# Weight loads of a transformer layer moved from the SyncE and GpSimd DMA queues to ScalarE's queue

### What does this kernel compute?

```python
def weight_quant(w):
    s = 1.0 / clip(mean(abs(w)), 1e-5)
    return clip(round(w * s), -1.0, 1.0) / s

xn = layernorm(x)                                  # x: [8, 2048, 2048] f32
qkv = quant(xn) @ wqkv.T                           # 16 heads, 4 kv heads, head size 128, rope
a = softmax(causal(q @ k.T / sqrt(128))) @ v
s = quant(rmsnorm(a)) @ wo.T
h = silu(quant(xn) @ weight_quant(w_gate).T) * (quant(xn) @ weight_quant(w_up).T)   # 8192 wide
g = silu(quant(rmsnorm(h)) @ weight_quant(w_down).T)
out = x + s * g
```

### What does the change do?

All loads of weight pieces, in both passes, go to ScalarE's queue, where they alternated between SyncE's and GpSimd's; all stores of rounded pieces go to GpSimd's queue, where they alternated as well. In the feed-forward stage the loads of the up weight, and every second load of the down weight, move from GpSimd's queue to ScalarE's. ScalarE's queue gets two DMA semaphores, and the rule by which a ScalarE instruction waits for the one before it takes no account of DMA entries. Two buffers of the first stage are given back after the qkv projection instead of before it, and `wacc` has 64 columns instead of 128.

```diff
--- before.py
+++ after.py
@@ -31,8 +31,10 @@
 ENGS = ("sync", "gpsimd", "tensor", "vector", "scalar")
 SEM_OF = {"sync": "sd", "gpsimd": "sg", "tensor": "st", "vector": "sv", "scalar": "ss"}
 DMA_SEMS = {"sync": ["da0", "da1", "da2", "da3"],
-            "gpsimd": ["ga0", "ga1", "ga2", "ga3"]}
-ALL_SEMS = ["st", "sv", "ss", "sd", "sg"] + DMA_SEMS["sync"] + DMA_SEMS["gpsimd"]
+            "gpsimd": ["ga0", "ga1", "ga2", "ga3"],
+            "scalar": ["ca0", "ca1"]}
+ALL_SEMS = (["st", "sv", "ss", "sd", "sg"] + DMA_SEMS["sync"]
+            + DMA_SEMS["gpsimd"] + DMA_SEMS["scalar"])
 
 
 class Arena:
@@ -70,7 +72,7 @@
         self.nc = nc
         self.ops = {e: [] for e in ENGS}
         self.cnt = {s_: 0 for s_ in ALL_SEMS}
-        self.rr = {"sync": 0, "gpsimd": 0}
+        self.rr = {"sync": 0, "gpsimd": 0, "scalar": 0}
         self.maxw = {e: {} for e in ENGS}
 
     def _waits(self, eng, waits):
@@ -131,7 +133,7 @@
                             e.nop().then_inc(sems[tok[0]], incn)
                         else:
                             inst.then_inc(sems[tok[0]], incn)
-                        if chain:
+                        if chain and incn == 1:
                             prev = tok[1]
                     elif drain:
                         e.drain()
@@ -219,7 +221,7 @@
     dvec = nc.alloc_sbuf_tensor("dvec", [128, 1], F32)
     omd = nc.alloc_sbuf_tensor("omd", [128, 1], F32)
     wsc = nc.alloc_sbuf_tensor("wsc", [128, 8], F32)
-    wacc = nc.alloc_sbuf_tensor("wacc", [128, 128], F32)
+    wacc = nc.alloc_sbuf_tensor("wacc", [128, 64], F32)
     wtot = nc.alloc_sbuf_tensor("wtot", [128, 1], F32)
 
     AB = Arena(nc, "ab", BF16, 69632)
@@ -343,7 +345,7 @@
         wsrc = wT.rearrange("(c p) n -> c p n", p=128)
         for i in range(npieces):
             ch, pc = divmod(i, npieces_per_chunk)
-            tok_d = p.dma(("sync", "gpsimd")[i % 2], AF.ap(wb_off + (i % 2) * WP, WP),
+            tok_d = p.dma("scalar", AF.ap(wb_off + (i % 2) * WP, WP),
                           wsrc[ch][:, pc * WP:(pc + 1) * WP],
                           waits=[red_tok[i % 2]] + (bar_w1 if i < 2 else []))
             red_tok[i % 2] = p.do("vector", lambda e, i=i: e.reduce_sum(
@@ -381,7 +383,7 @@
         out_tok = [None, None]
         for i in range(npieces):
             ch, pc = divmod(i, npieces_per_chunk)
-            tok_d = p.dma(("sync", "gpsimd")[i % 2], AF.ap(wb2 + (i % 2) * WP, WP),
+            tok_d = p.dma("scalar", AF.ap(wb2 + (i % 2) * WP, WP),
                           wsrc[ch][:, pc * WP:(pc + 1) * WP],
                           waits=[use_tok[i % 2]] + ((bar_w2 + [tv3]) if i < 2 else []))
             sap = wsc.ap()[:, col_s:col_s + 1]
@@ -395,7 +397,7 @@
             use_tok[i % 2] = tvq = p.do("vector", lambda e, i=i: e.scalar_tensor_tensor(
                 AB.ap(too + (i % 2) * WP, WP), AB.ap(t1o, WP), -1.0, AB.ap(t2o, WP),
                 ALU.add, ALU.add), inc=True)
-            out_tok[i % 2] = p.dma(("gpsimd", "sync")[i % 2], tdst[ch][:, pc * WP:(pc + 1) * WP],
+            out_tok[i % 2] = p.dma("gpsimd", tdst[ch][:, pc * WP:(pc + 1) * WP],
                                    AB.ap(too + (i % 2) * WP, WP), waits=[tvq])
             yield
         AF.give(wb2, 2 * WP)
@@ -540,7 +542,6 @@
     if phases >= 2:
         vtok_off = AB.take(NT * 516)
         wkb_off = AB.take(2 * NF * 512)
-        AF.give(xt_off, 2 * 2048); AF.give(y1_off, 2048)
         qev_off = AF.take(2 * 512)
         ta_off = AF.take(256)
         tb_off = AF.take(256)
@@ -635,6 +636,7 @@
                         p1_last.append(stage_tok)
         AB.give(wkb_off, 2 * NF * 512)
         AF.give(qev_off, 2 * 512); AF.give(ta_off, 256); AF.give(tb_off, 256)
+        AF.give(xt_off, 2 * 2048); AF.give(y1_off, 2048)
         AB.give(rq_off, 2 * 512); AB.give(stage_off, 4 * 2048)
         AB.give(qxf_off, NT * 2048)
 
@@ -892,7 +894,7 @@
                         .rearrange("(c p) n -> p c n", p=128),
                         waits=[wgt_tok[0]] + (tern_done + p2_last if Q == 0 and ob == 0 else [])))
                     tok_u.append(p.dma(
-                        "gpsimd", AB.t.ap()[:, wu_off + hf * 8 * 512:wu_off + (hf + 1) * 8 * 512]
+                        "scalar", AB.t.ap()[:, wu_off + hf * 8 * 512:wu_off + (hf + 1) * 8 * 512]
                         .rearrange("p (c n) -> p c n", n=512),
                         tu_d[hf * 1024:(hf + 1) * 1024, ob * 512:(ob + 1) * 512]
                         .rearrange("(c p) n -> p c n", p=128),
@@ -1044,7 +1046,7 @@
                 dmm_last = [None] * 4
                 for sl in range(4):
                     buf = wg_off if sl % 2 == 0 else wu_off
-                    tok_td = p.dma(("sync", "gpsimd")[sl % 2],
+                    tok_td = p.dma(("sync", "scalar")[sl % 2],
                                    AB.t.ap()[:, buf:buf + NF * 512]
                                    .rearrange("p (c n) -> p c n", n=512),
                                    td_d[sl * 2048:(sl + 1) * 2048, ob * 512:(ob + 1) * 512]
```

### What did one profiled run look like?

The page is one execution under the profiler, slowest core; times in us unless marked ns, Lnnn a source line. Parts: engine busy times, 40 slices in busy tenths (PEclk is TensorE's granted clock), DMA queues, the critical chain, the costliest instruction groups (busy, mean ns, idle before and its releaser), DMA issues.

```text
span 10762.7 us, 63905 instructions; the slowest of 8 cores (10690.4 to 10762.7 us)
## 1 busy us (share of the span) xinstructions
PE 4482.1 (42%) x19597; PEld 1984.7 (18%) x19950; DVE 3609.5 (34%) x5307; ACT 755.4 (7%) x722; POOL 360.7 (3%) x530
## 2 busy tenths in 40 slices
PE   1144441003111121223111468566855687378828
PEld 0011110001010010111000223223322333133313
DVE  6633335433454423443333300430034002600070
ACT  1000000000010000110000200100010001000100
POOL 0000000000000000000000000000000000000000
PEclk9977775556555555556555689778986898589959
DMA  1200126333353233443323043124321433043304
GB/s 50 63 16 16 32 57 218 120 124 73 125 203 129 83 106 114 162 145 75 109 98 111 4 117 125 63 71 149 111 92 44 144 125 110 20 152 125 122 4 149
DMA packets 414625, 1064.06 MB, mean 99 GB/s; under 512 B 17619, under 2 KB 275667, under 8 KB 358867
## 3 DMA queue, kind: packets, MB, share of 16 engines
q0 software_dynamic: 148448, 545.82, 16.7%
q1 hardware_dynamic: 265844, 514.14, 14.6%
HBM read 963.94 MB, written 144.70 MB: 103 GB/s over the span
## 4 chain that ended last, share of the span: by engine, by line
PE 36%; DVE 26%; DMA 25%; issue 7%; ACT 3%; DVEq 1%; POOL 1%; SPq 1%; ACTq 0%; POOLq 0%
PE quad L1058 8%; PE quad L914 7%; PE quad L906 7%; DMA ab<-tu 5%; DMA af<-wgT 4%; PE quad L575 4%; DVE ab L395 4%; DMA af<-wdT 4%; DMA af<-wuT 4%; ACT ab L686 3%; DMA ab<-qf 2%; PE quad L678 2%; DVE ab L388 2%; DVE ab L392 2%; PE quad L814 2%
## 5 line engine op out<-in xcount | busy, mean ns | idle before, releaser
L678 PE MATMUL quad<-ab 128*128 128x512 bf16 x597 | 269.6, 597 | 2889.6 <-DMA ab<-qf 2662.1
L906 PE MATMUL quad<-ab 128*128 128x512 bf16 x4016 | 1009.1, 403 | 461.3 <-DMA ab<-tg 456.0
L914 PE MATMUL quad<-ab 128*128 128x512 bf16 x4012 | 929.7, 379 | 103.8 <-DMA ab<-tu 99.5
L931 DVE SCALAR_TENSOR_TENSOR ab<-quad,c_au,ab 128x512 bf16<-128x512 f32 x256 | 192.2, 751 | 2116.8 <-PE quad L914 2116.8
L1058 PE MATMUL quad<-ab 128*128 128x512 bf16 x4012 | 884.7, 381 | 8.4 <-DVEq L1039 4.2
L686 ACT ACTIVATE ab<-quad,s128bc 128x2048 bf16<-128x2048 f32 x160 | 314.8, 1968 | 4867.1 <-PE quad L678 4867.1
L388 DVE TENSOR_SCALAR ab<-af,wsc 128x2048 bf16<-128x2048 f32 x192 | 246.9, 1286 | 1207.4 <-DMA af<-wgT 407.3
L678 PEld LDWEIGHTS quad<-ab 128*128 128x128 bf16 x640 | 68.0, 123 | 3047.9 <-issue 3043.5
L906 PEld LDWEIGHTS quad<-ab 128*128 128x128 bf16 x4096 | 409.8, 102 | 1028.1 <-issue 611.7
L349 DVE TENSOR_REDUCE wacc<-af 128x1 f32<-128x2048 f32 x192 | 438.9, 2286 | 327.8 <-DMA af<-wgT 109.9
L575 PE MATMUL quad<-ab 128*128 128x512 bf16 x1498 | 464.9, 478 | 179.0 <-DMA ab<-wqkvT 174.2
(11 more groups left out here) (179 smaller groups left out, 3626.5 us busy)
## 6 DMA issues: line engine op xcount, KB each, us to landing
ab<-tg SPq DMA_DIRECT2D x128, 1024.0 KB, 8.1
ab<-tu POOLq DMA_DIRECT2D x128, 1024.0 KB, 9.7
af<-wgT SPq DMA_DIRECT2D x64, 1024.0 KB, 6.0
af<-wgT POOLq DMA_DIRECT2D x64, 1024.0 KB, 6.2
af<-wuT SPq DMA_DIRECT2D x64, 1024.0 KB, 5.9
af<-wuT POOLq DMA_DIRECT2D x64, 1024.0 KB, 6.2
af<-wdT SPq DMA_DIRECT2D x64, 1024.0 KB, 5.7
af<-wdT POOLq DMA_DIRECT2D x64, 1024.0 KB, 6.1
```

Of the source, the lines that this page charges most:

```text
L678: tmm = p.do("tensor", lambda e, c=c, cc=cc, g=g, hh=hh: e.matmul(quad_ap(cc), AB.ap(kf_off + g * 2048 + c * 128, 128), AB.ap(qft_off + (h ...
L906: tg_mm = p.do("tensor", lambda e, f=f, ti=ti, gi=gi: e.matmul(quad_ap(gi), AB.ap(qxq_off + f * 512 + ti * 128, 128), AB.ap(wg_off + f * 5 ...
L914: tu_mm = p.do("tensor", lambda e, f=f, ti=ti, ui=ui: e.matmul(quad_ap(ui), AB.ap(qxq_off + f * 512 + ti * 128, 128), AB.ap(wu_off + f * 5 ...
L931: e.scalar_tensor_tensor(AB.ap(hq_off + ti * DI + ob * 512, 512), quad_ap(ui), st_au.ap()[:, tt:tt + 1], sg, ALU.mult, ALU.mult),
```

### How long did it take before?

| | |
|---|---|
| time, median of 3 runs | 10736.72 us (10726.76 to 10736.74) |
| profiled execution: its time, its span | 10764.2 us, 10762.7 us |
| spans of the eight cores | 10690.4 to 10762.7 us |
| busy, share of the span | TensorE 42%, VectorE 34%, ScalarE 7%, GpSimd 3% |
| share of the chain that ended last | TensorE 36%, VectorE 26%, DMA 25%, issue 7% |
| granted TensorE clock, 1800 to 5000 us | 0.52 to 0.54 |
| granted TensorE clock, 7500 to 9000 us | 0.85 |
| mean rate of the DMA over the span | 99 GB/s |

### What was expected?

The prediction took VectorE with its loads to set the pace in the attention stage, stalled by queue order. Savings of 1,080, 250 and 30 us sum to 1,360, so 9,377 us, given as 9,380, range 9,200 to 9,650.

### What happened to the run time?

The edit saved 12.3% of the run time.

The changed kernel takes 9429.87 us (median; 9418.17 to 9457.23) against 10753.25 us of the kernel before (10726.76 to 10768.73, measured beside it). The ratio is 0.8775, with a 95% interval of 0.876 to 0.879: 12% faster, 1,323 us. The prediction was 9,380 us in a range of 9,200 to 9,650.

The account below looks back on a forecast made before the run.

Parts of the forecast that it names:

- Rounding pieces no longer wait for a load issued late: Attention stage, 192 ternarising pieces: 6.0 us a piece instead of 12.5, 39.5 us a head, 1,080 us in all.
- The next head's queries and exp come earlier: Attention stage: query load no longer behind stores, exp beside the last two pieces; 250 of the mask's 585.6 us wait.
- stays about as it is: Attention stage's reducing pass: it has no stores, so its time was forecast to stay about the same.
- Up weight in the feed-forward stage: Feed-forward stage: the up-weight wait of 99.5 us was to lose perhaps 30 us.
- A piece at 7.4 us: Attention stage: piece cost at the range's top, 9,650 us, from loads that share bandwidth with stores.
- the other side: Attention stage: loads one after another, 12.0 us a piece; ScalarE adds 5 us to 64 heads; 10,800 us; slower 0.02.

### Why was the prediction right, and where its terms were off?

The main cause of the 1,323 us is queue order in the attention stage's rounding passes. In the kernel before, the load of piece i+1 stood in an engine's instruction list behind the store of piece i, and the store waits for VectorE to finish that piece; so two buffers overlapped nothing, and VectorE stood still for 1,205 us. With nothing but the stores swapped to the other of the two queues, no DMA on ScalarE at all, this wait fell to 286 us and the kernel took 9797 us instead of 10,728. Three entries of the trace of the kernel before show it, the end of one piece and the store and load behind the next:

```profile
2358.12 2.29 DVE L395 SCALAR_TENSOR_TENSOR ab<-ab 128x2048 bf16<-128x2048 bf16 x1
...
2372.94 0.54 POOL L111 DMA_DIRECT2D tg<-ab  x1 [23.63 <-DVE ab L395]
2373.47 0.53 POOL L111 DMA_DIRECT2D af<-wgT  x1
```

The load's buffer was free at 2360.41, when the piece that used it had ended, but the load was issued at 2373.47, 13 us later and right behind the store. The Trainium skill's page "DMA: Bandwidth & Descriptors", section "Anatomy of one DMA — SWDGE (gpsimd) path", says that a DMA's semaphore waits are held by the sequencer that issues it, before anything reaches the DMA engines. The trace agrees: the store was issued after a wait of 23.63 us on VectorE, and the load 0.53 us after it.

The prediction's sum was three terms, 1,080 + 250 + 30 = 1,360 us. The first two lay on the right path; one was 163 us too high and the other 137 too low, and the third brought nothing. That the sum came within 40 us of the measured 1,323 is partly luck.

- **Rounding pieces no longer wait for a load issued late: 1,080 us forecast, 917 measured** (VectorE's wait 1,205 to 288 us). The forecast let a piece start 6.9 us, the time of a load, after the end of the piece two places before, and so came to 12.0 us for two pieces, 6.0 us each. The changed kernel's trace has 12.9 to 14.3 us for two, 6.9 us each. Five such pieces in each of 27.4 heads are 5 x 0.9 x 27.4 = 123 of the 163 us missed, an estimate from one head. What it left out is the store: there are two store buffers, and VectorE's list makes each piece wait for the store two pieces back. A store landed in 3.0 to 3.4 us before and in 7.7 after in the first weight's rounding pass, and stores end 261 of the 288 us that are left. The time of a load would not have held either: its landing took 6.3 us in that pass before and 7.0 after. Moving the wait for the store to the instruction that writes the stored buffer won 60 us and uncovered a wait for loads of 235 us.
- **The next head's queries and exp come earlier: 250 us forecast, 387 measured** (the mask's wait for exp, 586 to 199 us). In the rounding passes it is 306.6 - 49.2 = 257 us, close to the forecast, and with half the stores put back on SyncE's queue the rounding passes' wait was 308 us again and the kernel took 9677 us. What the forecast put at nothing is the reducing pass, the first one over a weight, which "stays about as it is": there the query load stood behind piece loads on SyncE's queue that wait for VectorE, and the mask's wait fell from 122 to 35 us. It was still 121.5 us with only the stores swapped, and 35 us with half the stores but no loads on SyncE's queue. Another 24 us came from the last eight heads, which have no pieces, and 18 from between the passes; their cause stays open.
- **Up weight in the feed-forward stage: 30 us forecast, no gain measured.** Its wait did fall, from 99.5 to 53.5 us, yet the stage takes 4459 us in both kernels, and with these loads back on GpSimd's queue the kernel took 9429.63 us, against 9429.87. The mean of the eight cores shows where it goes: TensorE waits 42 us less in front of the up weight's matmuls, but 16 us more in front of the gate's, and it is busy 21 us longer with the gate's and 5 with the up weight's. A gate matmul takes 413 ns in the mean instead of 403 on the slowest core, and the granted clock of the stage is 0.82 instead of 0.83.

Two of the prediction's figures do not follow from their own terms. A piece at 7.4 us, said to be the top of the range, adds 5 x 1.4 x 27.4 = 192 us, which gives 9,569 us and not 9,650. And on the other side, 5 us lost in each of 64 heads beyond what the pieces win back are 320 us, which would be 11,057 us and not 10,800.

The other side that the prediction named, loads on one queue one after the other and ScalarE held up by them, did not come. A piece came every 6.9 us and not every 12.0, since a load runs while VectorE works on the piece before. ScalarE is indeed held: in one head it was idle for 50 us before an exp, released by its DMA issues, though QK was done 32 us before. But the seventh load is issued when VectorE is done with the fifth piece, so the exp runs beside the last two, and in that head VectorE had no wait at the mask.

The Trainium skill's same page, section "Issuing engines are not separate DMA queues", says that DMAs of all issuing engines run on the same 16 DMA engines, and that issuing from several only saves the sequencers' own issue time. The runs fit the first half: at the same 6.9 us a piece, 1 MB loads landed in 6.2 to 6.8 us (medians over both passes) from SyncE's and GpSimd's queues (stores swapped) and in 6.1 to 6.2 us from ScalarE's (changed kernel), and the feed-forward move brought no gain. On the second they differ: another issuing engine also gains here what no longer stands behind a waiting entry, 247 us by the run with half the stores back on SyncE's queue.

### What carries over to other kernels?

A DMA queue is an instruction list that runs in order, so read for each load what stands before it and for whom that waits; a store that waits for compute must not stand before the load that feeds the next compute. Swapping two queue names was worth 9% here and needed no third queue. When such a stall goes, do not price the new cycle with the transfer time of the old one: transfers that did not overlap before then do, and the next wait (here the store's landing, then again the load's) can stand close behind.

### What was not expected of the hardware?

Stores of 0.5 MB from GpSimd's queue landed in 3.0 us in the kernel before and in 7.0 to 7.7 us in the changed one (medians of the three weights), while the rounding pass of the first weight moved 110 GB/s before and 167 after. With stores and loads of a piece on the same of two queues they landed in 3.3 to 4.9 us at the same pace of pieces, 6.9 us, and nearly the same rate (219 GB/s inside a head, 231 in the changed kernel), so the rate alone does not explain the 7.7. One thing differs: with the stores swapped, as in the kernel before, a store is issued 0.4 to 0.5 us ahead of the next load, and in the changed kernel 0.4 us behind it (load at 2091.63, store at 2092.04 us). That the order is the cause was not tried.

In the feed-forward stage a longer wait for a weight can cost twice. TensorE's timeline around a change of weight, in the kernel before and then in the changed one:

```profile
7908.83 1.89 PE L906 MATMUL quad<-ab 128*128 128x512 bf16 x8 [2.68 <-DMA ab<-tg]
```

```profile
6598.46 3.30 PE L908 MATMUL quad<-ab 128*128 128x512 bf16 x8 [3.33 <-DMA ab<-tg]
6602.62 1.89 PE L908 MATMUL quad<-ab 128*128 128x512 bf16 x8 [0.86 <-DMA ab<-tg]
```

After an idle time of 2.68 us eight matmuls took 1.89 us, at a granted clock of 1.00, the 2.4 GHz level; after one of 3.33 us they took 3.30 us at a granted clock of 0.56, near the 1.2 GHz level, and the next eight were at 1.00 again. These are two cases and no rule: in the changed kernel eight matmuls after 3.34 us of idle time also took 1.89 us, and sixteen after 2.49 us took 5.40 us, where sixteen without a wait take 3.62. Over the stage the mean of such a matmul is 403 ns before and 413 ns after.
